# Scores through the product of both weights, a routing two query tiles later, and a GpSimd that waits for its own set behind each scatter

## The chip, the cores and the metric

The kernel runs on one core of a Trainium2 chip. The metric is the device time of one execution in microseconds. TensorE (PE) multiplies, VectorE (DVE) and ScalarE (ACT) do elementwise work and reductions, GpSimd (POOL) issues the indirect DMAs, SyncE (SP) issues the plain ones.

## What is computed

The input x is 2 x 1024 rows of 128. The rows are normalised (layer norm without weights), and to each row are added the result of a causal attention with one head of width 128 and the result of a mixture of 16 experts, of which each row uses the two with the largest router probability.

```python
xn = layernorm(x)
k, q, v = xn @ Wk.T + bk, xn @ Wq.T + bq, xn @ Wv.T + bv
scores = where(causal, q @ k.T * 128 ** -0.5, -inf)
attn = softmax(scores) @ v
probs = softmax(xn @ Wr + br)            # 16 experts
gate = probs of the two largest, else 0
y[e] = relu(xn @ W1[e] + b1[e]) @ W2[e] + b2[e]     # 128 -> 512 -> 128
out = x + attn + sum(gate[e] * y[e])
```

All inputs are f32.

## The kernel before

The 2048 rows are 16 tiles of 128, in four groups of four (`G = 4`, `NG = 4`). Every engine runs one hand-written list of instructions; semaphores order them between engines.

**Head.** SyncE issues all loads in one list. TensorE starts with matmuls on an identity (`keep_busy`), transposes the weights of the values, then the normalised rows of a group (`x_transposes`), which ScalarE copies to `xT`. `values(g)` multiplies `xT` with one weight matrix `wvr` that holds the value weights and the router weights side by side, so one product gives values and logits. `project_qk` makes queries and keys of a group, each with one 128x512 product from its own transposed weight, and ScalarE's `qk_copy` adds the bias and copies them to `qT` and `kT`. VectorE adds the router bias (`logits`), finds the two largest (`largest`), marks them (`choose`), and `rank(g)` turns a count made by TensorE (`ranks(g)`) into `slotrow`, the row in memory that each row and choice of the group goes to.

**Dispatch.** GpSimd scatters the normalised rows into regions of the experts in `slots_dram`: for each group and each of two choices, four indirect DMAs of 128 rows, 32 in all. Behind each it sets 128x256 values of a scratch tile `tick` to zero, and the set waits for the set two before it (`spaced`). A group's first scatter waits for its `slotrow`.

**Attention.** For each of the 16 query tiles TensorE makes the scores against all earlier keys of its batch (`scores`), VectorE adds the mask and takes the row maximum (`row_max`, which writes `negm`), ScalarE takes the exponential, TensorE transposes the probabilities and multiplies with the values (`attend`). Between them stand, at query tiles fixed by `RANKS2`, `RANKS3`, `ROWS` and `SUMS`, the later steps of the routing: the ranks of groups 2 and 3, the number of tiles of each expert (`tiles_of_experts`, `experts_of_tiles`), and the list of rows that each expert tile starts at (`rows_of_tiles`, which writes `erow`). With `erow`, SyncE first writes 16 blank blocks behind the experts' rows and loads the first row numbers to registers.

**Experts.** When all 32 scatters have landed (`rows_sent`), SyncE reads 47 tiles of 128 gathered rows ("slots") back, one DMA each, counted in chunks (`XG`: slots 0, 1, 2 and 3 alone, then 4 to 7, 8 to 11 and so on). For each, TensorE transposes it (`slot_transpose`, three tiles ahead), multiplies with the expert's first weights in two f16 parts (`hidden`) and with its second weights (`result`); VectorE scales the result into `ybuf` (`y_of`, which raises `y_done`), and GpSimd scatters it to `pairs_dram`, waiting for `y_done` right before the indirect DMA, with a 128x480 set behind each. At the end SyncE reads the pairs back, and VectorE and TensorE add them to the rows with their gates.

These are the lines of the dispatch before:

```python
for k, t in itertools.product(range(K), range(G * g, G * g + G)):
    pool.indirect_dma_start(slots_dram, ..., rows_i[:, t, :], None).then_inc(rows_sent, 16)
    if sets >= 2:
        pool.wait_ge(spaced, sets - 1)
    pool.memset(tick[:, sets % 2, 0:256], 0.0).then_inc(spaced, 1)
    sets += 1
```

## Time and profile before

| | us |
|---|---|
| median of 3 runs | 161.17 (160.86 to 161.55) |
| the profiled execution: its time | 160.88 |
| the profiled execution: its span, first to last instruction | 159.1 |

| engine | busy us | share of the span |
|---|---|---|
| PE | 146.9 | 92% |
| DVE | 109.8 | 69% |
| ACT | 113.4 | 71% |
| POOL | 116.6 | 73% |

Times in the rows are microseconds from the start of the span. L478 is line 478 of the kernel before. "[0.16 <-issue]" says that the engine was idle for 0.16 us before the instruction and what ended that; "issue" is time in which it waited for nothing that the profile shows. An f32 product shows as two passes, so "x4" on TensorE is two products.

### The profile page before, as it was taken

Reading aid. Unit: us, or ns where it says so; the run is one execution under the profiler, and the core shown is the slowest. Engines: PE = TensorE matmul, PEld = TensorE weight load, DVE = VectorE, ACT = ScalarE, POOL = GpSimd, SP = SyncE. Lnnn points to the kernel's source line nnn. Section 1 sums busy time; section 2 is a strip of 40 time slices with the busy share of each in tenths; the row PEclk is TensorE's granted clock in tenths of the full one; section 3 lists DMA queues with packets and bytes.
Section 4 is the critical chain, followed back from the end, with each engine's and each line's share of the span. In section 5 each row is a group of like instructions: output and inputs, shape, how many; then the busy total and the mean of one; then the engine's idle time right before and its main releaser. Section 6 shows DMA issues by size and latency. Waiting matters only on the chain.

```text
span 159.1 us, 5003 instructions
## 1 busy us (share of the span) xinstructions
PE 146.9 (92%) x1384; PEld 130.8 (82%) x1384; DVE 109.8 (69%) x445; ACT 113.4 (71%) x335; POOL 116.6 (73%) x190
## 2 busy tenths in 40 slices
PE   5888899998889999899999999999999999999770
PEld 5655745767867778899999999999999999999660
DVE  1799876798965589589998967677554564453493
ACT  3476997998786768379999787888878767755200
POOL 7523888988898893005998998989988988987710
PEclk9999999999999999999999999999999999999999
DMA  4649999996315531444574531001010001001995
GB/s 138 177 135 408 405 409 408 403 195 229 137 53 150 160 96 45 98 109 117 123 164 122 135 87 54 21 8 39 33 39 33 23 30 40 23 35 44 327 302 149
DMA packets 24649, 22.69 MB, mean 143 GB/s; under 512 B 5649, under 2 KB 18331, under 8 KB 24496
## 3 DMA queue, kind: packets, MB, share of 16 engines
q1 hardware_dynamic: 22096, 18.14, 36.9%
q0 software_dynamic: 2528, 4.24, 7.5%
q8 instruction: 12, 0.20, 0.5%
q14 instruction: 13, 0.11, 0.2%
HBM read 16.02 MB, written 7.32 MB: 147 GB/s over the span
## 4 chain that ended last, share of the span: by engine, by line
PE 82%; DVE 10%; ACT 3%; issue 2%; POOL 0%; ACTq 0%; POOLq 0%
PE pOO L1234 27%; PE pS L1090 9%; PE pOO L1140 9%; PE pS L1223 7%; PE pS L1222 7%; PE pS L1221 7%; PE pT L1103 4%; PE pT L1189 3%; PE pS L1042 3%; PE pS L991 3%; DVE xin L965 2%; PE pOO L1014 2%; DVE xin L961 2%; PE pT L1000 1%; DVE xin L973 1%
## 5 line engine op out<-in xcount | busy, mean ns | idle before, releaser
L623 ACT ACTIVATE xT<-pS,b1t 128x128 f32<-128x128 f32 x188 | 55.5, 408 | 19.2 <-PE pS L1223 19.2
L490 POOL DMA_INDIRECT pairs_dram<-ybuf,pair x47 | 47.2, 1004 | 22.0 <-DVE ybuf L916 12.3
L1234 PE MATMUL pOO<-w,xT 128*128 x376 | 52.0, 282 | 0.3 <-ACT xT L623 0.3
L1234 PEld LDWEIGHTS pOO<-w,xT 128*128 128x128 f32 x376 | 45.6, 192 | 0.5 <-ACT xT L623 0.5
L478 POOL DMA_INDIRECT slots_dram<-rows,slotrow x32 | 31.2, 974 | 10.1 <-issue 5.1
L916 DVE SCALAR_TENSOR_TENSOR ybuf<-pOO,unscale,b2t 128x128 f32<-128x128 f32 x47 | 16.4, 350 | 26.6 <-PE pOO L1234 25.9
L1221 PE MATMUL pS<-xT,w1hi 128*128 128x128 f16 x188 | 33.9, 219 | 0.0
L1222 PE MATMUL pS<-xT,w1hi 128*128 128x128 f16 x188 | 33.9, 219 | 0.0
L1223 PE MATMUL pS<-xT,w 128*128 128x128 f16 x188 | 33.9, 219 | 0.0
L1140 PEld LDWEIGHTS pOO<-v,probsT 128*128 128x128 f32 x144 | 18.2, 192 | 5.2 <-issue 2.8
L499 POOL MEMSET tick<- 128x480 f32 x42 | 22.4, 533 | 0.0
L1222 PEld LDWEIGHTS pS<-xT,w1hi 128*128 x188 | 21.3, 113 | 0.0
L1221 PEld LDWEIGHTS pS<-xT,w1hi 128*128 x188 | 21.3, 113 | 0.0
L1223 PEld LDWEIGHTS pS<-xT,w 128*128 x188 | 21.3, 113 | 0.0
L1140 PE MATMUL pOO<-v,probsT 128*128 128x128 f32 x144 | 19.0, 276 | 1.2 <-ACT probsT L590 0.6
L1090 PE MATMUL pS<-kT,qT 128*128 128x512 f32 (+3 forms) x48 | 18.1, 488 | 0.0
L581 ACT ACTIVATE probs<-pS,negm 128x128 f32<-128x128 f32 (+7 forms) x16 | 11.8, 738 | 7.5 <-DVE negm L827 7.5
L827 DVE CUSTOM_DVE_ANT_0 pS<-pS,causal 128x128 f32<-128x128 f32 (+7 forms) x16 | 12.2, 763 | 6.4 <-PE pS L1090 6.2
L904 DVE TENSOR_TENSOR xT<-pT,xT 128x128 f16<-128x128 f32 x47 | 13.7, 291 | 1.6
L903 DVE CAST xT<-pT 128x128 f16<-128x128 f32 x47 | 13.2, 280 | 0.6 <-PE pT L1189 0.5
L573 ACT ACTIVATE w1hi<-w,wscale 128x512 f16<-128x512 f32 x16 | 13.1, 831 | 0.0
L1189 PE MATMUL pT<-ident,slots 128*128 128x128 f32 x47 | 12.7, 274 | 0.1
(150 smaller groups left out, 218.1 us busy)
## 6 DMA issues: line engine op xcount, KB each, us to landing
w<-in_L_ffn_W SPq DMA_DIRECT2D x8, 1024.0 KB, 15.0
slots<-slots_dram SPq DMA_DIRECT2D x47, 65.0 KB, 2.0
w<-pairs_dram SPq DMA_DIRECT2D x8, 256.0 KB, 4.2
slots_dram<-slots SPq DMA_DIRECT2D x16, 65.0 KB
xin<-in_L_attn_x SPq DMA_DIRECT2D x4, 256.0 KB, 3.0
b2t<-in_L_ffn_b SPq DMA_DIRECT2D x1, 1024.0 KB, 8.3
out<-xin SPq DMA_DIRECT2D x8, 128.0 KB, 2.0
pairs_dram<-ybuf,pair POOLq DMA_INDIRECT x47
```

The costliest lines, as they stand in the source:

```text
L478: pool.indirect_dma_start(slots_dram, bass.IndirectOffsetOnAxis(ap=slotrow[:, k, t:t + 1], axis=0), rows_i[:, t, :], None).then_inc(rows_s ...
L490: pool.indirect_dma_start(pairs_dram, bass.IndirectOffsetOnAxis(ap=pair[:, j:j + 1], axis=0), ybuf[:, j % NYB, :], None, bounds_check=NT * ...
L499: pool.memset(tick[:, j % 2, :], 0.0).then_inc(room_made, 1)
L623: ins = nc.scalar.activation(hid[:, j % NHB, here], pA(j)[:, here], ACT.Relu, bias=bias_of[c])
L916: dve.scalar_tensor_tensor(out=ybuf[:, j % NYB, :], in0=pO[j % 2][:, 0:D], scalar=factor, in1=bias, op0=ALU.mult, op1=ALU.add).then_inc(y_ ...
L1090: ins = pe.matmul(pS[t % 2][:, a:z], qT[:, t * P:(t + 1) * P], kT[:, at + a:at + z], start=True, stop=True)
L1140: ins = pe.matmul(bank[:, 0:D], probsT[t % 2][:, j // G, j % G * P:(j % G + 1) * P], v[:, t // TB * TB + j, :], start=(j == 0), stop=(j == i))
L1189: pe.transpose(pT[j % 2][:, 0:D], slots[:, j, 0:D], ident[:, :]).then_inc(xs_done, 1)
L1221: pe.matmul(to, w_hi, x_hi, start=True, stop=False)
L1222: pe.matmul(to, w_hi, x_lo, start=False, stop=False)
L1223: ins = pe.matmul(to, w_lo, x_hi, start=False, stop=True)
L1234: ins = pe.matmul(pO[r % 2][:, 0:D], hid[:, r % NHB, c * P:(c + 1) * P], second_weights(r, c), start=(c == 0), stop=(c == NCH - 1))
```

## The change

- Queries go through both weights: TensorE multiplies the two weights once (`wqk`), the keys need no projection, and the scores are `qT` against `xT`. What the biases add to a key is in the bias of the queries; what bk adds to a whole row is one more column of `wvr` (`RK`), copied by ScalarE to `rowk`, and VectorE takes it off the row maximum and adds it again behind each `row_max`. Four `project_qk` products and copies and two weight transposes go.
- The loads of bk and bq move ahead of those of the router weights and of x's third group, and TensorE waits for them before the product of the weights. Values of group 0 wait for the copy of the product.
- Ranks of group 0 move behind the values of group 1.
- The routing moves on: `RANKS3` from query tile 4 to 6, `ROWS` from 6 to 8, `tiles_of_experts` one tile behind the ranks of group 3. SyncE's blank writes wait for an own semaphore (`blanks_known`) in place of `erow_done`.
- In the dispatch GpSimd waits, behind each scatter, for the 128x256 set that it has just issued (`step`), where the set waited for the set two before it.
- Work space of the experts moves from `xT` to a tile `work`, since `xT` now serves the scores; it takes the place of `kT`.

```diff
-    RANKS2, RANKS3, ROWS, SUMS = 2, 4, 6, 10
+    RANKS2, RANKS3, ROWS, SUMS = 2, 6, 8, 10
...
-    VR = D + E
+    RK, LG = 0, 1
+    VR = 1 + E + D
...
@@ SyncE
-            sp.dma_start(wqkv[:, 2, :], Wv).then_inc(wv_in, 16)
-            sp.dma_start(wvr[:, D:VR], Wr).then_inc(wr_in, 16)
-            sp.dma_start(wqkv[:, 0, :], Wq).then_inc(wqk_in, 16)
-            sp.dma_start(wqkv[:, 1, :], Wk).then_inc(wqk_in, 16)
+            sp.dma_start(wv, Wv).then_inc(wv_in, 16)
+            sp.dma_start(wq, Wq).then_inc(wqk_in, 16)
+            sp.dma_start(wkb[:, 0:D], Wk).then_inc(wqk_in, 16)
+            sp.dma_start(wkb[:, D:D + 1], bk.rearrange("(p a) -> p a", a=1)).then_inc(bqk_in, 16)
+            sp.dma_start(bq1[:, :], bq.rearrange("(p a) -> p a", a=1)).then_inc(bqk_in, 16)
+            sp.dma_start(wvr[:, LG:LG + E], Wr).then_inc(wr_in, 16)
...
-            sp.wait_ge(erow_done, 1)
+            sp.wait_ge(blanks_known, 1)
             sp.wait_ge(blank_made, 1)
             for row in rows_from(2 * TILE_COLS, 2 * TILE_COLS + E):
                 sp.dma_start(slots_dram[bass.ds(row, P), :], blank.bitcast(I32)).then_inc(blank_sent, 16)
+            sp.wait_ge(erow_done, 1)
             first_rows = list(rows_from(TILE_COLS, TILE_COLS + IDS))
...
@@ GpSimd
                     pool.indirect_dma_start(slots_dram, ...).then_inc(rows_sent, 16)
-
-                    if sets >= 2:
-                        pool.wait_ge(spaced, sets - 1)
-                    pool.memset(tick[:, sets % 2, 0:256], 0.0).then_inc(spaced, 1)
-                    sets += 1
+                    step(pool.memset(tick[:, 0, 0:256], 0.0))
...
@@ ScalarE
             def v_copy(g):
                 act.wait_ge(lg_read, g + 1)
+                nc.scalar.activation(rowk[:, G * g:G * g + G].rearrange("p (a b) -> p a b", b=2),
+                                     values_of(g)[:, :, :, RK], ACT.Identity, bias=qbias[:, 2:3],
+                                     scale=SCALE).then_inc(rowk_done, 1)
...
             normalise(0)
             xT_copy(0)
+            act.wait_ge(wT_done, 2)
+            nc.scalar.copy(both[:, 0:D + 1], pA(2)[:, 0:D + 1]).then_inc(wT_copied, 1)
+            nc.scalar.copy(qbias[:, 0:2], pA(2)[:, D + 1:D + 3])
+            nc.scalar.activation(qbias[:, 2:3], pA(2)[:, D + 2:D + 3], ACT.Copy, scale=SCALE).then_inc(wT_copied, 1)
             std_of(1)
-            act.wait_ge(wT_done, 2)
-            nc.scalar.copy(wqkT[:, :, :], pA(2)[:, 0:2 * D].rearrange("p (n d) -> p n d", n=2)).then_inc(wT_copied, 1)
             normalise(1)
             std_of(2)
+            act.wait_ge(wT_copied, 3)
             v_copy(0)
-            act.wait_ge(bqk_in, 32)
-            qk_copy(0)
             xT_copy(1)
-            qk_copy(1)
+            q_copy(0)
...
@@ VectorE
+            def blank_rows():
+                dve.wait_ge(total_read, 1)
+                dve.tensor_tensor(erow[:, 2 * TILE_COLS:2 * TILE_COLS + E], total[:, :], regions[:, 1, :],
+                                  ALU.add).then_inc(blanks_known, 1)
...
             def row_max(t):
...
-                dve.tensor_tensor_reduce(..., accum_out=negm[:, t:t + 1]).then_inc(max_done, 1)
+                step(dve.tensor_tensor_reduce(..., accum_out=negs[:, t:t + 1]))
+                dve.wait_ge(rowk_done, t // G + 1)
+                dve.tensor_scalar(negm[:, t:t + 1], negs[:, t:t + 1], rowk[:, t:t + 1], rowk[:, t:t + 1],
+                                  ALU.subtract, ALU.add).then_inc(max_done, 1)
...
@@ TensorE
             x_transposes(0)
             pe.wait_ge(wqk_in, 32)
-            for n in range(2):
-                ins = pe.transpose(pA(2)[:, n * D:(n + 1) * D], wqkv[:, n, :], ident[:, :])
-            ins.then_inc(wT_done, 1)
+            pe.wait_ge(bqk_in, 32)
+            pe.matmul(pA(2)[:, 0:D + 1], wq, wkb, start=True, stop=True)
+            pe.matmul(pA(2)[:, D + 1:D + 2], wkb[:, 0:D], bq1[:, :], start=True, stop=True)
+            pe.matmul(pA(2)[:, D + 2:D + 3], bq1[:, 0:1].broadcast_to([P, P]), wkb[:, D:D + 1], start=True,
+                      stop=True).then_inc(wT_done, 1)
             values(0)
-            pe.wait_ge(wT_copied, 2)
-            project_qk(0)
-            project_qk(1)
+            project_q(0)
             x_transposes(1)
+            values(1)
             pe.wait_ge(consts, 1)
             ranks(0)
-            values(1)
-            project_qk(2)
-            project_qk(3)
+            project_q(1)
             x_transposes(2)
```

## Rows read from the trace of the kernel before

**Rows 1.** The page, chain of work that ended last, share of the span by engine.
```profile
PE 82%; DVE 10%; ACT 3%; issue 2%; POOL 0%; ACTq 0%; POOLq 0%
```
**Rows 2.** Windows of the span: busy us of each engine, PEclk, DMA share, GB/s.
```profile
1.70:5.20 3.50, 3.41 (x15) 3.11 (x16) 1.25 (x8) 0.80 (x3) 3.30 (x26) 1.00 0.75 208
...
69.78:147.40 77.62, 77.62 (x945) 77.62 (x946) 51.18 (x171) 62.26 (x211) 65.27 (x86) 1.00 0.23 62
```
**Rows 3.** Timeline of GpSimd in the dispatch: start us, us, engine, line, operation.
```profile
14.40 1.20 POOL L478 DMA_INDIRECT slots_dram<-rows,slotrow  x1 [4.96 <-DVE slotrow L711]
...
16.11 0.97 POOL L478 DMA_INDIRECT slots_dram<-rows,slotrow  x1 [0.17 <-issue]
...
59.85 0.96 POOL L478 DMA_INDIRECT slots_dram<-rows,slotrow  x1 [0.16 <-issue]
60.81 0.33 POOL L483 MEMSET tick<- 128x256 f32 x1
```
**Rows 4.** Timeline of SyncE's queue: blank writes, first slot read, eighth and ninth.
```profile
46.97 9.52 SPq L394 DMA_DIRECT2D slots_dram<-slots  x16
...
62.39 0.37 SPq L403 DMA_DIRECT2D slots<-slots_dram  x1
...
66.99 0.85 SPq L403 DMA_DIRECT2D slots<-slots_dram  x2
```
**Rows 5.** DMA issues, us to landing: the reads issued at 62.39 and 66.99.
```profile
slots<-slots_dram SPq DMA_DIRECT2D x1, 65.0 KB, 2.0
...
slots<-slots_dram SPq DMA_DIRECT2D x1, 65.0 KB, 1.9
```
**Rows 6.** Timeline of TensorE: transposes of slot 0 and of slot 4.
```profile
66.79 0.30 PE L1189 MATMUL pT<-ident,slots 128*128 128x128 f32 x1
...
69.78 0.30 PE L1189 MATMUL pT<-ident,slots 128*128 128x128 f32 x1
```
**Rows 7.** Timeline of VectorE and GpSimd at the end of the expert stage.
```profile
142.49 0.35 DVE L916 SCALAR_TENSOR_TENSOR ybuf<-pOO,unscale,b2t 128x128 f32<-128x128 f32 x1 [0.85 <-PE pOO L1234]
...
143.62 0.98 POOL L490 DMA_INDIRECT pairs_dram<-ybuf,pair  x1 [0.23 <-issue]
...
149.79 0.35 DVE L916 SCALAR_TENSOR_TENSOR ybuf<-pOO,unscale,b2t 128x128 f32<-128x128 f32 x1 [1.10 <-PE pOO L1234]
150.91 0.99 POOL L490 DMA_INDIRECT pairs_dram<-ybuf,pair  x1 [0.39 <-issue]
```
**Rows 8.** Timeline of GpSimd in the setup: instructions behind its own sets.
```profile
1.43 0.29 POOL L434 TENSOR_SCALAR_AFFINE_SELECT ident<-ident 128x128 f32<-128x128 f32 x1 [0.24 <-POOL ident L433]
...
3.46 0.19 POOL L450 MEMSET slots<- 128x128 f16 x1
3.73 0.29 POOL L451 TENSOR_SCALAR_AFFINE_SELECT slots<-slots 128x128 f16<-128x128 f16 x1
```
**Rows 9.** Timeline of the head: the second std, values, logits, ranks and slotrow.
```profile
7.74 0.30 ACT L507 ACTIVATE std<-mv,epsc 128x4 f32<-128x4 f32 x1
...
7.90 1.25 PE L1014 MATMUL pOO<-slots,xT 128*128 128x144 f32 x8 [0.46 <-ACT xT L519]
...
9.56 0.19 DVE L671 TENSOR_TENSOR lg<-pOO,brb 128x64 f32<-128x64 f32 x1
...
12.16 0.18 PE L1028 MATMUL pOO<-slots 128*128 128x16 f16 x1 [0.86 <-issue]
...
13.17 0.28 DVE L711 TENSOR_REDUCE slotrow<-at 128x8 int32<-128x128 f32 x1
```
**Rows 10.** DMA issues, us to landing: the load of bk.
```profile
bqk<-in_L_attn_bk SPq DMA_DIRECT2D x1, 0.5 KB, 4.9
```
**Rows 11.** The chain in order of time: two projections, then four transpose passes.
```profile
9.14 1.72 PE pS L1042 x4
10.86 0.44 PE pT L1000 x4
```
**Rows 12.** Timeline of TensorE: its first passes.
```profile
1.77 3.35 PE L991 MATMUL pS<-ident 128*128 128x128 f32 x14 [1.77 <-POOL ident L434]
```

More of the change, by code:

```diff
@@ L92, in attention_and_top2_experts @@
         qT = sb("qT", [P, NT * P], F32)
-        kT = sb("kT", [P, NT * P], F32)
+        work = sb("work", [P, NT * P], F32)
         v = sb("v", [P, NT, D], F32)
@@ L104, in attention_and_top2_experts @@
         brb = sb("brb", [P, E], F32)
-        bqk = sb("bqk", [P, 2], F32)
+        bq1 = sb("bq1", [P, 1], F32)
+        qbias = sb("qbias", [P, 3], F32)
+        rowk = sb("rowk", [P, NT], F32)
+        negs = sb("negs", [P, NT], F32)
         total = sb("total", [P, E], F32)
@@ L191, in attention_and_top2_experts @@
         ones16 = early_f16(P)
-        wqkv = early(3 * D).rearrange("p (n d) -> p n d", n=3)
-        wqkT = early(2 * D).rearrange("p (n d) -> p n d", n=2)
-        wvr = early(VR)
+        wv = early(D)
+        wq = early(D)
+        wkb = early(D + 1)
+        both = early(D + E + D + 1)
+        wqk, wvr = both[:, 0:D], both[:, D:D + VR]
         pick = early(NT * TOP).bitcast(U32).rearrange("p (t n) -> p t n", n=TOP)
@@ L203, in attention_and_top2_experts @@
         assert hid_w + xslot_w <= NT * P
-        hid = xT[:, 0:hid_w].rearrange("p (s h) -> p s h", s=NHB)
-        xslot = xT[:, hid_w:hid_w + xslot_w].bitcast(F16).rearrange("p (s a d) -> p s a d", s=NXS, a=2)
-        diag = [a[:, :].rearrange("p (t s) -> p t s", s=P) for a in (qT, kT)]
+        hid = work[:, 0:hid_w].rearrange("p (s h) -> p s h", s=NHB)
+        xslot = work[:, hid_w:hid_w + xslot_w].bitcast(F16).rearrange("p (s a d) -> p s a d", s=NXS, a=2)
+        diag = [a[:, :].rearrange("p (t s) -> p t s", s=P) for a in (qT, xT)]
         w1lo = w1[:, :, :].rearrange("p e h -> p (e h)").bitcast(F16).rearrange("p (e h) -> p e h", e=2 * E)
@@ L220, in values_of, with pQ @@
         def values_of(g):
[L222 to L227 removed]
+            banks = pS[1] if g == 1 else pOO
+            return banks[:, :].rearrange("p (a c) -> p a c", a=2)[:, :, 0:2 * VR].rearrange("p a (b c) -> p a b c", b=2)
+        def pQ(g):
+            return pA((0, 1, 3, 3)[g])
         x_in = [sem(f"x_in{g}") for g in range(NG)]
@@ L471, in _ @@
             pool.wait_ge(xn_pool, 2)
-            sets = 0
             for g in range(NG):
@@ L496, in _ @@
                         pool.wait_ge(room_made, j - 1)
-                    else:
-                        pool.wait_ge(spaced, sets - 1 + j)
                     pool.memset(tick[:, j % 2, :], 0.0).then_inc(room_made, 1)
@@ L523, in v_copy, with q_copy @@
                 act.wait_ge(lg_read, g + 1)
+                nc.scalar.activation(rowk[:, G * g:G * g + G].rearrange("p (a b) -> p a b", b=2),
+                                     values_of(g)[:, :, :, RK], ACT.Identity, bias=qbias[:, 2:3],
+                                     scale=SCALE).then_inc(rowk_done, 1)
                 nc.scalar.copy(v[:, G * g:G * g + G, :].rearrange("p (a b) d -> p a b d", b=2),
-                               values_of(g)[:, :, :, 0:D]).then_inc(v_copied, 1)
-            def qk_copy(n):
-                g, which = n // 2, n % 2
-                act.wait_ge(proj_done, n + 1)
-                nc.scalar.activation((qT, kT)[which][:, G * P * g:G * P * (g + 1)], pQ(n), ACT.Identity,
-                                     bias=bqk[:, which:which + 1]).then_inc(qk_copied, 1)
+                               values_of(g)[:, :, :, LG + E:VR]).then_inc(v_copied, 1)
+            def q_copy(g):
+                act.wait_ge(proj_done, g + 1)
+                nc.scalar.activation(qT[:, G * P * g:G * P * (g + 1)], pQ(g), ACT.Identity,
+                                     bias=qbias[:, 0:1]).then_inc(q_copied, 1)
             nc.scalar.activation(loaded[:, :], ident[:, 0:1], ACT.Sqrt)
@@ L553, in _ @@
             xT_copy(2)
-            qk_copy(2)
+            q_copy(1)
             normalise(3)
@@ L759, in experts_of_tiles @@
             def experts_of_tiles():
-                dve.tensor_tensor(erow[:, 2 * TILE_COLS:2 * TILE_COLS + E], total[:, :], regions[:, 1, :], ALU.add)
                 dve.tensor_scalar(limit[:, :], total[:, E - 1:E], float((E - 1) * REGION), None, ALU.add)
@@ L873, in _ @@
                     rank(3)
+                    blank_rows()
+                if t == RANKS3 + 1:
                     tiles_of_experts()
-                if t == RANKS3 + 1:
                     experts_of_tiles()
@@ L1006, in values @@
                     pe.wait_ge(wr_in, 16)
-                    pe.wait_ge(wT_copied, 1)
+                    pe.wait_ge(wT_copied, 2)
+                if g == 1:
+                    pe.wait_ge(wT_copied, 3)
                 if g >= 2:
```

60 lines of the change are left out of this document (22 added, 38 removed).

## The prediction

> **What bounds the kernel now.** I read the page first: TensorE holds 82% of the chain that ended last, so the first question is whether TensorE work taken away comes back as time [rows 1]. The table by stage answers for the long one: from 69.78 us to 147.40 us TensorE is busy 77.62 of 77.62 us, and nothing in this change touches those instructions [rows 2]. What can move is when that stage starts. It starts with the tiles of gathered rows ("slots"), which SyncE reads back once all 32 scatters of the dispatch have landed, and the scatters are GpSimd's.
>
> So I went to GpSimd's timeline of the dispatch [rows 3]. It is a metronome: a scatter of 0.97 us, a 128x256 set of 0.33 us, 0.16 us of gap. From the second scatter (16.11) to the last (59.85) there are 30 intervals, 43.74 / 30 = 1.458 us each. No group of eight scatters waits for its ranks: only the first row shows a release by slotrow. The dispatch is bound by GpSimd alone, from 14.40 on.
>
> Next, what follows its end [rows 4]. SyncE issued the first slot read at 62.39, which is 2.54 us after the last scatter began. Slot 0 landed at 62.39 + 2.0 = 64.39. Slot 7, the last of the chunk of slots 4 to 7, was issued at 66.99, 4.60 us after slot 0, and landed at 66.99 + 1.9 = 68.89 [rows 5]. Against that stands TensorE [rows 6]: it transposed slot 0 at 66.79 and slot 4 at 69.78. So the dispatch has 2.4 us of slack at slot 0 but only 69.78 - 68.89 = 0.89 us at slot 4, of which I count 0.8 as usable. TensorE and GpSimd's dispatch finish almost together; whichever is made later sets the end.
>
> **The wait behind each scatter.** Before, a set waits only for the set two before it, long done. After, GpSimd must see its own set complete before it goes on. Queued behind that wait is the next scatter, and behind the last scatter all of SyncE's slot reads and then TensorE's expert stage. What does a scatter cost that can't be prepared ahead? The dispatch of before doesn't show it, but the expert stage does, since there each scatter of line 490 waits for VectorE's result [rows 7]. The result that ended at 142.49 + 0.35 = 142.84 was followed by its scatter at 143.62, 0.78 us later, and 149.79 + 0.35 = 150.14 by 150.91, 0.77 later; seven such pairs from 137 us on all give 0.77 or 0.78. In the last one GpSimd had no set to run; in the first it had been busy until 0.23 us before, and the lead-in passed under that work. So a scatter starts about 0.77 us after the wait ahead of it is released, and this lead-in belongs to the queue, not to the engine's work. In the dispatch of before it lies hidden under the previous scatter and set, and 0.16 us of it shows.
>
> With the new wait nothing can hide it: scatter 0.97 + set 0.33 + lead-in 0.77 = 2.07 us an interval in place of 1.458, 0.61 more. Over 31 intervals: 19.0 us. The bounds: from below, ordinary GpSimd instructions that waited for their own predecessor started 0.08 us (3.46 + 0.19 to 3.73) and 0.24 us (the idle time of the row at 1.43) after it [rows 8]; if a scatter did as they do, the gap would be 0.16 to 0.40 us, that is 0 to 7.4 us in all. From above, the first scatter of the dispatch itself began 0.95 us after its slotrow (13.17 + 0.28 to 14.40) [rows 3, 9]: 31 x (0.95 - 0.16) = 24.5 us. I take 0.77: it is the same kind of instruction, with a busy engine and with an idle one.
>
> The Trainium skill ("DMA: Bandwidth & Descriptors", section "Anatomy of one DMA — SWDGE (gpsimd) path") puts the sequencer's dispatch of such a DMA at about 50 ns. By that the wait would be nearly free and the sum some 19 us smaller; the 0.77 us rows speak against it, and it is kept as a rival.
>
> **The head.** The first scatter hangs on slotrow of group 0 [rows 9]. Values of group 0 began at 7.90, as soon as xT was copied. Now three small matmuls stand ahead of them, through near 8.1, and a ScalarE copy of 129 columns, some 0.3 us: 8.45 (estimates from the durations in these rows). Two further small copies push the second std from 7.74 to about 8.65, and with it the moments that stand ahead of the logits on VectorE: 9.56 becomes about 10.55. Ranks of group 0 now stand behind values of group 1 on TensorE; these need the second xT copy, which follows the logits by three ScalarE copies and ends near 12.2, and take 1.25 us as the values at 7.90 did, so ranks come near 13.45 in place of 12.16. First scatter: 14.40 + 1.25 = 15.65. Bounds: 0 if the logits' path is as quick as now; +2.8 if the two bias loads, which TensorE now awaits, take the 4.9 us that one of them took before [rows 10]: issued near 3.9, they would land at 8.8, where TensorE is ready for them at 7.2.
>
> **What costs or gains nothing.** Four key projections go, 0.86 us each (1.72 for two) [rows 11], 3.4 us of TensorE; ScalarE loses four copies. VectorE gets 16 small subtract-and-add steps with a wait each, some 0.35 us a tile (0.2 us like the small add at 9.56, and the waits on either side) [rows 9], 5.6 us at most. All of this lies ahead of slot 0's transpose at 66.79, which in the new kernel stands still until the slot lands past 84; without that cover the balance would be -3.4 to +2.2 us. Ranks of group 3 come two query tiles later, about 45 in place of 38.9; the scatters that need them would begin at 15.9 + 24 x 2.07 = 65.6, so 20 us cover it. The 16 blank writes took 9.52 us from 46.97 [rows 4] and are needed only before the reads, past 80.
>
> **The sum.** Last scatter begins at 15.65 + 45.45 (59.85 - 14.40) + 19.0 = 80.1. First slot read 2.54 later, 82.6; that is 20.2 us later than now. Slot 7 lands at 82.6 + 4.6 + 1.9 = 89.1, and TensorE transposes slot 4 near 89.2 in place of 69.78: +19.4 us. From there to the end nothing changes. TensorE's clock: its first 14 passes of the kernel took 3.35 us, 0.24 each, where later four passes took 0.44, 0.11 each; the granted clock reads 1.00 (2.4 GHz) in that stretch as in the others [rows 2, 11, 12]. An engine that stood idle some 18 us may start in this way again and lose 14 x 0.13 = 1.85 us; between slots 0 and 4 it waits about 1.5 us for slot 7 anyway, so I add 0.4 (bounds 0 and 1.85). Against the profiled execution, 160.88 us with a span of 159.1: 160.88 + 19.4 + 0.4 = 180.7 us. That execution stands 0.3 us under the median of 161.17.
>
> The Trainium skill ("TensorE: Matmul & The Clock Gate", "Part 1: The HAM clock gate") says that an idle TensorE falls to 1.2 GHz; by it the 1.85 us would be the better guess than the 0 of the granted clock.
>
> **The rivals.** (a) A short lead-in: a scatter behind its own set behaves as the waits of the setup. For it: the waits of the setup [rows 8]. Against: the seven pairs. Then 0.08 to 0.24 us more an interval, 2.5 to 7.4 us, and with +1.25 - 0.8: 163.8 to 168.7 us, slower still. The 50 ns of the Trainium skill's page ("DMA: Bandwidth & Descriptors") would put it at the lower end. (b) The other side: the wait fits into the 0.16 us gap that is there already, and the first scatter is no later. Then slots land as now, TensorE comes up to 3.4 us sooner and gains until slot 7 stops it: 0.8 us, 160.1 us. It decides only if the wait costs under 0.8 / 31 = 0.026 us a scatter; with a first scatter 1.25 late it ends at 161.3, no change. (c) That the wait isn't one: excluded, as each set raises the count that is waited for right behind it.
>
> **How the numbers follow.** The long lead-in has 0.88, rival (a) 0.06, rival (b) 0.04, half of it with the late head, and 0.02 for something not seen. For the likeliest: lead-in 0.66 to 0.95 (the 0.66 is 0.77 less some 0.1 for a signal's way from VectorE, which GpSimd's own set may not need) gives 177.3 to 186.3; with the head and the clock I set 176.5 to 186. What a measurement of this kernel tells from no change is about 0.5% (three runs lie within 160.86 and 161.55). Faster by more 0.03, within 0.02, slower 0.95.
>
> **What would show it.** Scatter starts on GpSimd 2.07 us apart, each gap after the set 0.7 to 0.9 us and put down to the set; last scatter near 80; SyncE's wait for the scatters some 20 us longer; TensorE idle from about 64 to 84, with the chain running through GpSimd and the slot reads there; a shorter stall before slot 4; then 1.73 us a tile as before. It is wrong if scatters come every 1.5 us (rival a or b), if the first one starts before 14.4 or after 17, or if a rank of a later group, not the set, releases a scatter.

## The result, and the profile after

The changed kernel takes 164.26 us (median of ten runs, 163.64 to 165.13) against 161.20 us before (ten runs): a ratio of 1.0196, interval 1.0167 to 1.0225. The change makes the kernel 3.1 us slower, not the 19.5 us of the forecast; rival (a), the short lead-in, named 163.8 to 168.7. The profiled execution took 164.54 us with a span of 162.4, so its span is 3.3 us longer than before. All ratios in this text leave executions out that the measurement set aside as disturbed; in the run of the kernel before with the wait alone (below) these are three of six, and its profile is of such a one.

First the page after: the chain of work that ended last, share of the span by engine.

```profile
PE 51%; POOL 25%; issue 7%; DVE 6%; DMA 5%; SPq 2%; ACT 2%; ACTq 0%; POOLq 0%
```

TensorE held 82% of it before [rows 1]; now a quarter is GpSimd's. So the dispatch has become the bound, as forecast. By how much it is late shows in the waits (who waited for whom: total us, times, longest us):

```profile
POOL slots_dram L488 <- POOL tick L490: 8.6, 31, 0.3
POOL slots_dram L488 <- DVE slotrow L715: 5.1, 1, 5.1
PEld pT L1196 <- DMA slots<-slots_dram: 2.5, 3, 1.3
```

GpSimd waits 31 times for its own set, 0.28 us each and not 0.77. Its timeline (start us, us, engine, line, operation, idle time before and what ended it) answers to [rows 3]:

```profile
15.22 1.21 POOL L488 DMA_INDIRECT slots_dram<-rows,slotrow  x1 [5.06 <-DVE slotrow L715]
16.43 0.33 POOL L490 MEMSET tick<- 128x256 f32 x1
17.04 0.96 POOL L488 DMA_INDIRECT slots_dram<-rows,slotrow  x1 [0.28 <-POOL tick L490]
...
62.59 0.97 POOL L488 DMA_INDIRECT slots_dram<-rows,slotrow  x1 [0.28 <-POOL tick L490]
...
64.16 1.12 POOL L488 DMA_INDIRECT slots_dram<-rows,slotrow  x1 [0.28 <-POOL tick L490]
```

It is still a metronome: from 17.04 to 62.59 there are 29 intervals, 45.55 / 29 = 1.571 us each, against 1.458 before. The last scatter begins at 64.16, 4.31 later: 0.82 from the late first one, the other 3.5 from 31 intervals that are 0.11 longer. The chain then runs through the landing of the last scatter and the slot reads (start us, us, what):

```profile
64.16 2.63 DMA slots_dram<-rows,slotrow
...
67.03 0.37 SPq L414
```

On TensorE, two stalls of the routing (the waits for slotrow and for spread), and then the transposes of slot 0 and slot 4, which answer to [rows 6]:

```profile
45.04 2.02 PE L1149 MATMUL pOO<-v,probsT 128*128 128x128 f32 x16 [0.64 <-DVE slotrow L715]
...
50.16 0.43 PE L1078 MATMUL pOO<-spread,ones 128*128 128x96 f32 x2 [1.80 <-DVE spread L787]
...
68.81 0.33 PE L1196 MATMUL pT<-ident,slots 128*128 128x128 f32 x1 [0.80 <-DMA slots<-slots_dram]
...
73.08 0.33 PE L1196 MATMUL pT<-ident,slots 128*128 128x128 f32 x1 [1.13 <-DMA slots<-slots_dram]
```

Slot 4 is transposed at 73.08 in place of 69.78: +3.30, the whole difference of the spans. From there the two traces run alike to the end. A second thing stands in these rows. Without the 0.80 us of waiting TensorE would have reached slot 0 at 68.0, not 66.79, although 3.4 us of key projections are gone. So the rest of the change has a price of its own, hidden behind the late slots. About half of these 1.2 us goes with a lower granted clock in the head of this execution (0.76 from 14 to 21 us): run e3 below, where the clock reads 1.00 there, passes slot 0 at 67.35.

### The profile page after: what moved, and what is told of

Same layout as the page of the kernel before. It is cut to its first block, busy times and chain, and to the rows that moved or that the text cites. A ratio compares the mean times of both kernels' runs of the same rounds, so it can differ in the third digit from the quotient of the medians.

```text
span 162.4 us, 5032 instructions
## 1 busy us (share of the span) xinstructions
PE 145.6 (90%) x1380; PEld 132.0 (81%) x1380; DVE 114.3 (70%) x461; ACT 111.8 (69%) x337; POOL 117.1 (72%) x190
## 4 chain that ended last, share of the span: by engine, by line
PE 51%; POOL 25%; issue 7%; DVE 6%; DMA 5%; SPq 2%; ACT 2%; ACTq 0%; POOLq 0%
PE pOO L1241 27%; POOL slots_dram L488 19%; POOL tick L490 6%; PE pS L1230 6%; PE pS L1229 6%; PE pS L1228 6%; PE pT L1196 3%; DMA slots<-in_L_attn_Wv 2%; SPq L414 2%; DVE xin L978 2%; DMA slots_dram<-rows,slotrow 2%; DVE xin L974 2%; DMA slots<-slots_dram 1%; DVE xin L986 1%; PE pS L1004 1%
## 5 line engine op out<-in xcount | busy, mean ns | idle before, releaser
L627 ACT ACTIVATE work<-pS,b1t 128x128 f32<-128x128 f32 x188 | 53.8, 373 | 20.9 <-PE pS L1230 20.9
L1241 PE MATMUL pOO<-w,work 128*128 x376 | 52.0, 282 | 0.3 <-ACT work L627 0.3
L1241 PEld LDWEIGHTS pOO<-w,work 128*128 128x128 f32 x376 | 45.6, 192 | 0.5 <-ACT work L627 0.5
L1228 PE MATMUL pS<-work,w1hi 128*128 128x128 f16 x188 | 33.9, 219 | 0.0
L1230 PE MATMUL pS<-work,w 128*128 128x128 f16 x188 | 33.9, 219 | 0.0
L1229 PE MATMUL pS<-work,w1hi 128*128 128x128 f16 x188 | 33.9, 219 | 0.0
L1229 PEld LDWEIGHTS pS<-work,w1hi 128*128 x188 | 21.3, 114 | 0.0
L1228 PEld LDWEIGHTS pS<-work,w1hi 128*128 x188 | 21.3, 113 | 0.0
L1230 PEld LDWEIGHTS pS<-work,w 128*128 x188 | 21.3, 113 | 0.0
L1099 PE MATMUL pS<-xT,qT 128*128 128x512 f32 (+3 forms) x48 | 18.7, 505 | 0.0
L917 DVE TENSOR_TENSOR work<-pT,work 128x128 f16<-128x128 f32 x47 | 13.7, 291 | 1.6
L916 DVE CAST work<-pT 128x128 f16<-128x128 f32 x47 | 13.2, 281 | 1.6 <-PE pT L1196 1.6
```

The source lines that it names most:

```text
L627: ins = nc.scalar.activation(hid[:, j % NHB, here], pA(j)[:, here], ACT.Relu, bias=bias_of[c])
L1099: ins = pe.matmul(pS[t % 2][:, a:z], qT[:, t * P:(t + 1) * P], xT[:, at + a:at + z], start=True, stop=True)
L1228: pe.matmul(to, w_hi, x_hi, start=True, stop=False)
L1229: pe.matmul(to, w_hi, x_lo, start=False, stop=False)
L1230: ins = pe.matmul(to, w_lo, x_hi, start=False, stop=True)
L1241: ins = pe.matmul(pO[r % 2][:, 0:D], hid[:, r % NHB, c * P:(c + 1) * P], second_weights(r, c), start=(c == 0), stop=(c == NCH - 1))
```

## The experiments

**What the wait costs, and why it isn't 0.77 us.** The pair scatters of the expert stage, from which the 0.77 us was read, are bounds-checked; those of the dispatch are not. In the kernel before, the view of one source line shows what this makes of them (instruction, durations in ns, first and last start in us):

```profile
L490 POOLq MOVE  x47: 29/29/29, 72.6 to 150.2; - x47
L490 POOL DMA_INDIRECT pairs_dram<-ybuf,pair x47: 982/985/1251, 73.4 to 150.9; - x47
```

A register move stands in GpSimd's queue ahead of each of them, and it starts 0.7 to 0.8 us before its scatter. The last one starts at 150.2, right behind VectorE's result (150.14): the move holds the wait, and 0.7 us pass between it and the scatter. What the queue does in them no row shows; this text calls it preparing the scatter. Line 478, the dispatch, has no such move. Theory "carrier": what counts is which instruction holds the wait. If the scatter holds it, it is prepared while it waits; if something ahead of it does, the preparation comes afterwards. Rival "own engine": a signal of the engine's own is cheap, and 0.77 us is what a signal of another engine costs.

Run e1 is the changed kernel with the bounds check of the pair scatters on the dispatch.

```diff
                     pool.indirect_dma_start(slots_dram, ...,
-                                            rows_i[:, t, :], None).then_inc(rows_sent, 16)
+                                            rows_i[:, t, :], None, bounds_check=E * REGION - 1,
+                                            oob_is_err=False).then_inc(rows_sent, 16)
```

> The changed kernel, with a bounds check on the 32 scatters of the dispatch, as the scatters of the expert stage have one; it puts a register move ahead of each scatter, and the wait for the own set then comes ahead of the move. Theory 'carrier': GpSimd's queue prepares a scatter (some 0.6 us) ahead of the wait that the scatter carries itself, but behind a wait that a register move or an event carries ahead of it. Then the gap behind each set goes from 0.28 to 0.7 to 0.8 us, scatters come about 2.05 us apart, the last one near 79, the time about 178 to 180 us. Theory 'own engine': a signal of GpSimd's own set is cheap and one of another engine costs 0.77 us, whatever carries the wait. Then the gap stays near 0.28 to 0.33 us, scatters come 1.57 to 1.62 us apart and the time is 164 to 166 us.

Measured: 181.52 us, ratio 1.1257 (1.1230 to 1.1283). Its waits, the source line and the end of its dispatch:

```profile
POOL slots_dram L488 <- POOL tick L491: 24.8, 31, 0.8
```
```profile
L488 POOLq MOVE  x32: 29/29/29, 14.2 to 79.8; - x32
L488 POOL DMA_INDIRECT slots_dram<-rows,slotrow x32: 966/971/1236, 15.1 to 80.5; - x32
```
```profile
79.41 0.33 POOL L491 MEMSET tick<- 128x256 f32 x1
80.54 0.97 POOL L488 DMA_INDIRECT slots_dram<-rows,slotrow  x1 [0.80 <-POOL tick L491]
```

The set ends at 79.74, the last move starts at 79.8, its scatter at 80.54. The same signal of the same engine now costs 0.80 us, and the forecast's last scatter (80.1) and time (180.7) appear almost to the number; the first scatter (15.1) is 0.5 us earlier than forecast, and the interval, 2.11 us, a little longer. "Own engine" falls.

This run is also the one in which TensorE stands idle as long as the forecast had it. The transposes of slot 0 and slot 4:

```profile
84.92 0.48 PE L1197 MATMUL pT<-ident,slots 128*128 128x128 f32 x1 [17.04 <-DMA slots<-slots_dram]
...
89.67 0.30 PE L1197 MATMUL pT<-ident,slots 128*128 128x128 f32 x1
```

After 17.04 us of idle time the granted clock reads 0.50 from 84.90 to 87.00 us, its lower level (1.2 GHz), 0.60 in the next 2 us, and 1.00 from 89 us on. Slot 4 follows slot 0 by 4.75 us in place of 2.99 before [rows 6], 1.76 more, and waits for no load.

Run e8 keeps the register move but takes the wait off the scatter: the old spacing, where the set waits for the set two before it.

```diff
...
+                                            rows_i[:, t, :], None, bounds_check=E * REGION - 1, ...
-                    step(pool.memset(tick[:, 0, 0:256], 0.0))
+                    if sets >= 2:
+                        pool.wait_ge(spaced, sets - 1)
+                    pool.memset(tick[:, sets % 2, 0:256], 0.0).then_inc(spaced, 1)
+                    sets += 1
```

> The changed kernel with the old spacing, and the bounds check added to each scatter of the dispatch (a register move ahead of it, as the pair scatters have). Here the wait sits on the set and not on the scatter. Theory 'the wait's carrier': the register move has no wait to hold, is done ahead while the scatter before runs, and costs nothing or little: interval 1.46 to 1.6 us, time 162.9 to 164.5 us. Rival 'a scatter with a bounds check takes 0.5 us more to prepare, whatever waits': interval about 2.0 us as in the run with its own wait and the bounds check, last scatter near 77 us, time 177 to 180 us.

Measured: 163.03 us, 1.0123 (1.0105 to 1.0142), as the same kernel without the check (e3, below). The source line and a late interval:

```profile
L490 POOLq MOVE  x32: 29/29/29, 14.5 to 57.9; - x32
L490 POOL DMA_INDIRECT slots_dram<-rows,slotrow x32: 967/972/1205, 15.4 to 61.0; - x32
```
```profile
59.50 0.97 POOL L490 DMA_INDIRECT slots_dram<-rows,slotrow  x1 [0.17 <-issue]
60.47 0.33 POOL L495 MEMSET tick<- 128x256 f32 x1
60.96 0.97 POOL L490 DMA_INDIRECT slots_dram<-rows,slotrow  x1 [0.17 <-issue]
```

The last move runs at 57.9, two intervals ahead of its scatter at 60.96, and the interval is 1.46 us again. So the bounds check itself costs nothing that shows here; only a wait in front of it does.

Run e2 tests the same on the other wait, slotrow, whose first scatter began 0.94 us behind it in the changed kernel (13.99 + 0.29 to 15.22). There an event in GpSimd's queue (line 486, one for each group, the first at 14.3 us) stands ahead of the scatter, as the group opens with several waits. A tiny set is put ahead to take the others, so that the scatter holds slotrow itself.

```diff
+                if g == 0:
+                    pool.memset(tock[:, :], 0.0)
                 pool.wait_ge(slotrow_done, g + 1)
```

> The changed kernel, but the first scatter of the dispatch carries the wait for slotrow alone: its three other waits are taken by a 128x1 set ahead of it. Theory 'carrier': the scatter is prepared ahead of the wait for VectorE, so it starts 0.25 to 0.4 us after slotrow in place of 0.94; the first scatter near 14.6 in place of 15.22, all others 0.6 earlier too, and the time 0.4 to 0.6 us shorter (163.7). Theory 'own engine': VectorE's signal costs what it did, the first scatter stays 0.8 to 0.95 us behind slotrow and the time stays 164.3.

Measured: 163.79 us, 1.0153 (1.0134 to 1.0172). VectorE's slotrow, then the scatter on GpSimd:

```profile
13.86 0.29 DVE L718 TENSOR_REDUCE slotrow<-at 128x8 int32<-128x128 f32 x1
```
```profile
14.44 1.29 POOL L491 DMA_INDIRECT slots_dram<-rows,slotrow  x1 [4.26 <-DVE slotrow L718]
```

From 14.15 to 14.44: 0.29 us in place of 0.94, behind another engine's result. The last scatter began at 63.37, 0.8 us earlier. The gain in time is about 0.4%, and the two ratios' intervals touch (1.0167 to 1.0172). The profile shows the earlier scatters, not that gain: it is of the longest of the five executions (164.86), in which the granted clock read 0.83 from 50 to 60 us and TensorE came to slot 0 at 70.08, waiting for no slot.

**What the wait is worth, and what the rest is.** Run e3 is the changed kernel with the old spacing (the second part of e8's diff alone); e4 is the kernel before with the own wait alone (the reverse of it).

> The changed kernel with the old spacing: the set waits for the set two before it, no scatter waits for its own set. Scatters come 1.457 us apart, the last one near 60.7 in place of 64.16. If the own wait is the whole loss, the time is that of before or a little under (160.5 to 161.3). If the rest of the change has a loss of its own that the late slots cover, TensorE reaches slot 0 near 68.0 as in the changed kernel, 1.2 us later than before, and the time is 162.2 to 162.6.

> The kernel before with nothing changed but the wait for the own set behind each scatter. The wait costs 0.11 us a scatter as in the changed kernel, so the last one begins 31 x 0.11 = 3.5 us later, 63.3; of these 0.9 us are slack at slot 4, and the time is 163.3 to 164.0. If the loss of the changed kernel comes from its late head and routing, the time here is under 162.5.

Measured: e3 162.93 us, 1.0107 (1.0087 to 1.0126); e4 1.0157 (1.0105 to 1.0209). So the rest of the change costs 1.7 us by itself, the wait about 2.5 us by itself, and both together 3.1: they overlap. (The 2.5 is a mean of two groups, as shown below.) Two late things lie side by side, TensorE on its way to the slots and the slots themselves, and the later one decides. In e3 the last scatter begins at 60.42 and no transpose of a slot waits for a load: slot 0 is at 67.35 and slot 4 at 70.46, 0.68 us later than before; the stalls of the routing are there (0.65 and 1.82 us). In e4 the last scatter begins at 63.41, 3.56 later than before, as 31 x 0.11 says. The chain of e4, then TensorE:

```profile
63.41 4.04 DMA slots_dram<-rows,slotrow
67.69 0.37 SPq L403
```
```profile
69.52 0.33 PE L1182 MATMUL pT<-ident,slots 128*128 128x128 f32 x1 [2.27 <-DMA slots<-slots_dram]
```

This execution, 165.43 us, has more than the wait in it: the last scatter landed after 4.04 us where the changed kernel's took 2.63, and after 2.27 us of idle time TensorE's granted clock from 66 to 75 us read 0.81. The two shortest of the six executions (162.80 and 163.36) have a mean granted clock of 0.997, the other four (165.22 to 165.69) of 0.983 to 0.986: the wait alone costs 1.6 to 2.2 us in the first group and some 4 us in the second.

Runs e14 and e6 test "side by side" from both ends. e14 is the changed kernel with the rest repaired (routing order of before, no second step in row_max; both below) and its own wait kept. e6 keeps everything but puts the two routing constants back.

```diff
-    RANKS2, RANKS3, ROWS, SUMS = 2, 6, 8, 10
+    RANKS2, RANKS3, ROWS, SUMS = 2, 4, 6, 10
```

> The changed kernel with its own wait behind each scatter, but the routing order of before and no second step in row_max: the wait's price once the rest costs nothing. Theory 'the wait moves the last scatter by 31 x 0.11 us and a late first one': last scatter 63.2 to 64.2 us, the transposes of slot 4 wait until 72.5 to 73.1 us where the kernel without a wait passes them at 69 to 70 us, the end is 2.5 to 3.3 us later, less the slack: 163.0 to 164.2 us. Rival 'the wait costs only what shows beside the same rest, 1.4 us': 162.5 to 162.9 us.

> The changed kernel, its own wait kept, with the two routing steps alone put back (RANKS3, ROWS = 4, 6). Theory 'two bounds in parallel': the wait behind the scatters puts the last scatter at 64.2 us and the transposes of slot 0 and slot 4 wait for their loads; TensorE reaching them 2 us earlier only waits longer, so the time stays at 163.5 to 164.5 us and the idle time ahead of the transposes of the slots grows from about 2 to about 4 us. Rival 'the losses add': the time falls by the 1.7 to 2.5 us of the routing stall, to 161.8 to 162.6 us.

Measured: e14 164.43 us, 1.0181 (1.0152 to 1.0210), against 1.0018 for the same repair with the old spacing (e11); e6 164.66 us, 1.0211 (1.0186 to 1.0235). e14 decides: whether the rest is repaired or not, the kernel with its own wait takes the same time within the intervals (1.0181 and 1.0196), so the rest costs nothing that shows beside the wait, and the wait alone is worth 1.0181 / 1.0018, about 1.6% or 2.6 us. e6 agrees, but it decides little, as its edit gains nothing without the wait either (e5, below). The chain of e14, the transpose of slot 0, and the stretch behind it (us, busy us of PE, PEld, DVE, ACT, POOL with their counts, granted clock, DMA share, GB/s):

```profile
64.12 3.98 DMA slots_dram<-rows,slotrow
68.34 1.82 DMA slots<-slots_dram
```
```profile
70.21 0.33 PE L1192 MATMUL pT<-ident,slots 128*128 128x128 f32 x1 [2.48 <-DMA slots<-slots_dram]
```
```profile
70.00:76.00 6.00, 5.77 (x53) 5.45 (x54) 3.91 (x15) 2.94 (x10) 0.00 (x0) 0.72 0.55 120
```

In this execution (165.9 us) TensorE came early, stood idle 2.48 us and went on at a granted clock of 0.72, part of the stretch at the lower of its two levels (1.2 of 2.4 GHz). It reached slot 4 at 74.53, 1.45 us later than the changed kernel, without waiting for a load there: in this execution the late slot 0 and the lower clock behind it set the end, not slot 7. In the changed kernel itself the same stretch reads 1.00. The six executions are in two groups, 163.72 to 163.90 (mean granted clock 0.987 to 1.000) and 164.97 to 166.36 (0.976 to 0.982).

**What the rest consists of.** Theory "routing block": the routing steps, moved two query tiles on and put back to back on VectorE, hold up the instructions that feed TensorE. Rival "too much on VectorE": the 16 second steps of row_max, 0.27 us each, which the forecast had costed at nothing under the cover of the wait.

Run e5: e3 with the two constants of e6.

> The changed kernel with the spacing of the kernel before (a set waits for the set two back, the scatter behind it for none of its own) and with the two routing steps put back to their old places in the rounds (RANKS3, ROWS = 4, 6). Theory 'the routing move stalls TensorE': in the changed kernel and in the run with the old spacing alone TensorE stood 0.65 us for slotrow and 1.8 us for spread, in rounds 6 to 8; both idle spans go away, the key projections that the change removed are gained, and the time falls from 162.93 by 1.7 to 2.5 us, to 160.4 to 161.2 us. Rival 'the loss of the other parts is made at the head': the stall moves but the 1.3 us that the scores of the first groups are late stay, and the time is 162.3 to 163.0 us.

Measured: 163.36 us, 1.0122 (1.0097 to 1.0147): no gain, against the theory. But the two constants don't undo the move: tiles_of_experts and experts_of_tiles still stood in one round, 12 steps from 40.21 to 42.73 us, and TensorE still waited:

```profile
44.92 0.43 PE L1085 MATMUL pOO<-spread,ones 128*128 128x96 f32 x2 [1.49 <-DVE spread L794]
```

In its profiled execution the granted clock also read 0.83 from 40 to 50 us, where e3's read 1.00; how much of the missing gain that is, no run separates.

Run e9 puts tiles_of_experts back one round ahead as well; e10 has the changed routing order and leaves the second step of row_max out (the maximum is taken as it comes; rowk is neither subtracted nor added, which changes negm by rounding); e11 does both. All have the old spacing.

```diff
                 if t == RANKS3:
                     rank(3)
                     blank_rows()
+                    tiles_of_experts()
                 if t == RANKS3 + 1:
-                    tiles_of_experts()
                     experts_of_tiles()
```
```diff
...
-                                              accum_out=negs[:, t:t + 1]))
-                dve.wait_ge(rowk_done, t // G + 1)
-                dve.tensor_scalar(negm[:, t:t + 1], negs[:, t:t + 1], rowk[:, t:t + 1], rowk[:, t:t + 1],
-                                  ALU.subtract, ALU.add).then_inc(max_done, 1)
+                                         accum_out=negm[:, t:t + 1]).then_inc(max_done, 1)
```

> The old spacing, and now all of the old routing order: RANKS3, ROWS = 4, 6 and also tiles_of_experts back into round 4, one round ahead of experts_of_tiles. In the run with the two constants alone these two still stood back to back on the vector engine (13 small steps, 40.21 to 42.76 us) and TensorE still stood 1.49 us for spread. Theory 'the routing block stalls TensorE': split over two rounds the idle time ahead of spread falls to 0.4 to 0.7 us as in the kernel before and the time falls from about 163.0 to 161.0 to 162.0 us. Rival 'the vector engine has too much to do in all': the 16 steps that form negm (0.27 us each, 4.4 us) stay, the stall only moves, 162.6 to 163.3 us.

> The old spacing and the changed routing order, but the row maximum is written straight into negm: the second step of each row_max (subtract rowk, add rowk, 0.27 us, 16 of them) is left out, which changes negm by rounding alone. Theory 'the routing block stalls TensorE': the block of 13 steps stays back to back, one or two negm steps fewer lie in it, the idle time ahead of spread falls from 1.8 to 1.3 to 1.6 us, the time by 0.3 to 0.6 us to 162.3 to 162.7 us. Rival 'the vector engine has too much to do in all': the time falls by 1.5 us or more, to 161.4 us or below.

> The old spacing, all of the old routing order, and no second step in row_max. What then still differs from the kernel before: one folded projection for two, its key row term in the values product, and the order of the head. If routing and negm are the whole cost of the rest of the change, TensorE is ahead by the removed key projections where the head has not eaten them (1.0 us at the seventh round): 160.2 to 161.2 us. If the head costs as well, 161.2 to 162 us.

Measured: e9 161.92 us, 1.0064 (1.0043 to 1.0085); e10 161.48, 1.0026 (1.0006 to 1.0045); e11 161.54, 1.0018 (1.0000 to 1.0036). The wait for spread in e9 and in e10:

```profile
46.13 0.43 PE L1085 MATMUL pOO<-spread,ones 128*128 128x96 f32 x2 [0.66 <-DVE spread L794]
```
```profile
48.51 0.43 PE L1081 MATMUL pOO<-spread,ones 128*128 128x96 f32 x2 [1.38 <-DVE spread L794]
```

By the ratios to the kernel before, the second steps cost 1.3 us (e3 to e10), the routing order 0.7 (e3 to e9), and both together 1.4 (e3 to e11), about as much as the larger. For e10 the rival's number was nearer, though a wait of 1.38 us for spread is left in it. Slot 4 in e3 and in e10:

```profile
70.46 0.30 PE L1203 MATMUL pT<-ident,slots 128*128 128x128 f32 x1 [0.25 <-DVE work L924]
```
```profile
69.03 0.30 PE L1199 MATMUL pT<-ident,slots 128*128 128x128 f32 x1
```

It comes 1.43 us earlier in e10, and only 0.44 of that stands at spread (1.82 to 1.38): the steps cost elsewhere in the attention rounds too, not in the routing block alone. The gain of e9 rests on the times; its profile is of the longest of six executions (163.16), with a granted clock of 0.76 from 14 to 21 us and slot 4 at 72.03.

Part of e3's loss is neither theory's. Its span is 1.6 us longer than before, but slot 4 is only 0.68 later; the other 0.9 stands at the end, where a pair scatter's data landed after 2.96 us and the reading back of the pairs began 76.87 us behind slot 4 in place of 76.07. In e10 (2.96) and e11 (3.13) it is the same, in the changed kernel not (76.21). So in e10 TensorE passes slot 4 0.75 us earlier than before, and the span gains nothing by it (159.2 against 159.1). Why these scatters land later is not known.

**A lower clock in the head, and a faster kernel.** Runs e7 and e12 have no set between the scatters at all, e7 with the two constants of e6, e12 with both repairs of e11.

```diff
-                    step(pool.memset(tick[:, 0, 0:256], 0.0))
```

> The changed kernel without any set between the scatters and with the two routing steps put back. Theory 'TensorE sets the time once the dispatch is early': scatters follow one another at about 1.28 us as the last pair at the kernel's tail does, the last begins near 55 us (group 3's slots are known at 43 to 45 us, eight scatters behind that), the first slots are read well ahead of 66 us, and the time is that of the run with the old spacing and the old routing places, 160.4 to 161.2 us. Rival 'the spacing protects something': without it the scatters crowd the DMA queues that the stores and loads beside them use, or the vector engine's port, the routing gets slower, and the time is 162 us or more.

> No set between the scatters, all of the old routing order and no second step in row_max. The dispatch ends 5 us earlier than with the old spacing, and TensorE did not wait for slots there, so the time is that of the run with the old spacing and the same two edits, 160.2 to 161.2 us; with the own wait in its place it would be bounded by the slots, as the changed kernel was, at 163 to 164 us. If crowded scatters delay the loads or the vector engine, 161.5 us or more.

Measured: e7 162.84 us, 1.0090 (1.0063 to 1.0117), 0.5 us under e5, which has the sets; e12 161.28, 1.0004 (0.9983 to 1.0025). Scatters follow one another by 1.27 us, the last begins at 55.43 in e7, and neither run is slower than the same kernel with the sets (e5 and e11): for the time, the spacing isn't needed here. The 0.5 us are no more than a hint, as the two ratios' intervals overlap. But e7 missed its 161.2, with the two routing steps still in one round as in e5 (1.2 us of waiting for spread), and e12 only reached the kernel before. Its head shows what is left: where the removed projections leave TensorE idle (0.95 us ahead of the transposes of group 2, 1.29 behind them), the granted clock of 14 to 21 us fell to 0.76 in this execution, as in the changed kernel's, and the values of group 2 took 2.02 us:

```profile
14.00:21.00 7.00, 4.91 (x24) 4.51 (x25) 5.49 (x37) 4.92 (x11) 4.80 (x5) 0.76 1.05 401
```
```profile
16.73 2.02 PE L1024 MATMUL pOO<-slots,xT 128*128 128x145 f32 x8 [1.29 <-ACT xT L522]
```

The profiled executions of e3 and e10, with the same head, read 1.00 there and 1.25 us; so it doesn't fall in each. The times of e12 agree: five of its twelve executions took 160.37 to 160.62 us, with a mean granted clock of 0.992 to 1.000, the other seven 161.28 to 162.17, with 0.983 to 0.989. e13 fills the two idle spans of e12 with products that nobody reads; e15 does so in the changed kernel.

```diff
             project_q(1)
+            pe.wait_ge(q_copied, 1)
+            keep_busy(3)
             x_transposes(2)
+            keep_busy(4)
             values(2)
```

> The best so far (no set, old routing order, no second step in row_max) with seven filler products of TensorE in the two idle spans of the head: three ahead of the transposes of group 2 (0.95 us idle) and four behind them (1.29 us idle), 0.24 us each as in the kernel's own warm-up; they write a bank that is free then and change no result. Theory 'the idle spans that the removed projections leave let the clock fall': in the run without fillers the values product of group 2 took 2.02 us where it takes 1.25 at the full clock, and the granted clock of 14 to 21 us was 0.76; with fillers it is 1.00 there, and the time falls from 161.3 to about 160.5 us, a little under the kernel before. Rival 'the clock falls in some executions whatever TensorE does there': 0.76 again, 161.3 us, or later by the fillers' overhang of 0.1 to 0.3 us.

> The changed kernel, its own wait and all its other parts kept, with the same seven filler products in the head. By the theory that two bounds lie side by side, the slots (73.0 us for slot 4) hold the end whatever TensorE does ahead of them: 163.8 to 164.4 us, with the granted clock of 14 to 21 us at 1.00 in place of 0.76. By the rival that the head's clock is what the change costs: 162.9 to 163.5 us.

Measured: e13 160.70 us, 0.9969 (0.9955 to 0.9983), faster than both kernels, by 0.3% than the one before. The same two rows:

```profile
14.00:21.00 7.00, 5.85 (x41) 4.67 (x39) 5.80 (x39) 5.68 (x13) 4.81 (x5) 1.00 1.05 408
```
```profile
16.72 1.25 PE L1024 MATMUL pOO<-slots,xT 128*128 128x145 f32 x8 [0.41 <-ACT xT L522]
```

All eleven executions of e13 (160.29 to 161.12) have a mean granted clock of 0.992 or more: the slower group is gone.

e15 took 165.68 us, 1.0274 (1.0235 to 1.0313): as expected the fillers gain nothing where the slots are late, but all six executions (164.59 to 167.45) lie above the expected band's top of 164.4, which no theory here foresaw. Its profiled execution (164.77 us) is near the lower end of its runs, has the clock at 1.00 in the head and waits 1.46 us for the slot load at 73.30, so the longer executions weren't seen in a profile. That they lose their time as e4 and e14 did, by a lower clock behind the slots, is a guess, and the mean clocks don't support it: 0.989 in the shortest execution (164.59) and 0.987 to 0.990 in the longer ones.

## Why the prediction was wrong

- **The bound** was right: the dispatch is GpSimd's metronome, with 0.8 us of slack at slot 4, and its end sets the end of the kernel once it is later than that. Put the measured last scatter into the prediction's own sum and it comes out: 64.16 + 2.54 + 4.6 + 1.9 = 73.2 us, measured 73.08. That it comes out to 0.1 us is partly luck, as its parts are off both ways: 2.87 us to the first read, slot 7 issued 3.67 behind it and landed after 2.3.
- **The price of the wait is the step that failed**: "a scatter starts about 0.77 us after the wait ahead of it is released", 0.61 more an interval, 31 times, 19.0 us. Measured: 0.28 in place of 0.16 us, 1.571 in place of 1.458 us an interval, 3.5 us in all. The seven pairs [rows 7] are real, but they belong to scatters whose wait sits on a register move ahead of them, and so does the upper bound of 0.95, whose wait sits on an event. e1, e8 and e2 show this in three ways: 0.80 us with the wait on a register move, no loss with a register move that has no wait, 0.29 in place of 0.94 with slotrow on the scatter itself. The nearer rows were the setup's [rows 8], which the prediction had as rival (a) with 0.06: 0.08 to 0.24 more a scatter, measured 0.11, and 164.26 us lies at the low end of its 163.8 to 168.7. "The same kind of instruction" was the wrong test; its companions in the queue were not the same.
- The Trainium skill's dispatch of about 50 ns ("DMA: Bandwidth & Descriptors", "Anatomy of one DMA — SWDGE (gpsimd) path") was the better guide in size for this wait, which adds 0.11 us. The 0.7 us from register move to scatter in e1 agrees with it no better than the pairs did.
- **The head** was right in direction and near in size: the first scatter at 15.22, forecast 15.65, within its bounds, by the path that was named (ranks at 12.96, forecast 13.45). The bias loads were in time.
- **"Costs or gains nothing"** named its cover, a TensorE idle until past 84 us, and the cover shrank with the wait: TensorE stood still 0.80 us at slot 0. Without it the rest costs 1.7 us (e3), inside the named -3.4 to +2.2: mostly VectorE's second steps and the routing order; in e3's profile 0.9 us of it stands at the end of the kernel, where the sum had nothing change. The ranks of group 3 came at 44.78, forecast about 45. But the prediction counted the routing as covered by the scatters alone; that its block of steps would also hold TensorE, in the changed kernel for 1.80 us, it had not named.
- **The clock**: +0.4 us; the changed kernel's profile shows nothing of it at the slots (1.00), but a fall in the head (0.76 from 14 to 21 us) that was not forecast. Where TensorE did stand idle as long as forecast (e1, 17.04 us), the clock fell to 1.2 GHz and slot 4 came 1.76 us later behind slot 0 than before: near the upper bound of 1.85. Of this about 1 us is net, where the sum had 0.4: slot 7, issued near 86.65 and landed 2.0 us later, would have held slot 4 until some 88.7 anyway (an estimate from these rows). Idle spans of 2.27 and 2.48 us at the slots (e4, e14) were followed by 0.81 and 0.72.
- **Slower** came true with a chance of 0.95, but 164.26 us lies 12 us under the range, which stood on one reading of one group of rows.

Left open: why the last scatter's data land after 2.3 to 2.6 us in some executions and after 4.0 in others (e4, e14), the late landing of the pairs in e3, e10 and e11, and the longer executions of e15.

## What to carry to other kernels

Before a wait is priced by a similar one elsewhere in the trace, look which instruction holds it: a scatter that holds the wait itself starts 0.28 us after its release here, one with a register move (a bounds check) or an event ahead of it 0.8 to 0.95. The same 31 waits make a kernel of 164 us or one of 181. And where two late things lie side by side, a part that is "covered" has to be costed with the cover at its smallest: the rest of this change, 1.7 us alone, was free beside the wait, and mending it alone (e14) gave nothing that shows.

## What the runs showed of the hardware

- GpSimd's queue runs ahead of its engine: register moves without a wait ran two intervals (3.1 us) ahead of their scatters in e8, and one with a wait starts as soon as this is released, with 0.7 us to its scatter (e1).
- Idle spans of 0.95 and 1.29 us of TensorE, 0.6 us of work between them, came with a granted clock of 0.76 from 14 to 21 us in some executions (e12) and of 1.00 in others (e3, e10); with both spans filled it read 1.00 (e13), and the median fell by 0.6 us (161.28 to 160.70).
- After 17.04 us of idle time TensorE ran at 1.2 GHz (e1: granted clock 0.50 from 84.90 to 87.00 us, 1.00 from 89).
- Sets between scatters weren't needed: without them the scatters of the dispatch follow every 1.27 us in place of 1.46, with no loss in time (e7, e12).
